# Order of the first loads, of the weight copies and of the first hidden products in a four-layer fp32 transformer kernel

## The edit

x is loaded in two halves of 512 KB, behind wk and wq, each with its own semaphore. The broadcast row constants come in two transfers: the first 256 columns (b_proj) behind w0a, the other 2048 columns behind w1b. TensorE centres wq directly behind wk, its filler is 7 products and not 14 + 6, and H.0.0 and H.0.1 are made in two column halves of 256 tokens, the halves of the first pair first. ScalarE copies w0a, w0b, w1a and w1b between the steps of the linear attention; GpSimd takes the fourth rstd (S.0.3) before it adds biases, and bdiff later. VectorE's order follows these.

```diff
-HEAT = (14, 4, 4, 4, 6, 4, 6, 4, 4, 4, 4, 4)
+HEAT = (7, 4, 4, 4, 6, 4, 6, 4, 4, 4, 4, 4)
...
 
 
 PE_ORDER = """
-heat.0 wc.wk T.0.0 T.0.1 heat.4 K.0 wc.wq T.0.2 T.0.3 K.1 q.0 ks.0 K.2 q.1 ks.1 K.3 q.2 ks.2 X.0 ks.3 X.1 X.2 X.3 q.3
-vk OT.0 OT.1 M OT.2 pr.0 pr.1 pr.2 OT.3 T.1.0 T.1.1 pr.3 H.0.0 H.0.1 H.0.2 T.1.2 H.0.3 H.1.0 H.1.1 H.1.2 T.1.3 H.1.3
-Y.0.0 Y.0.1 H.2.0 H.2.1 H.2.2 Y.1.0 Y.1.1 fs H.2.3 H.3.0 ws H.3.1 H.3.2 vt.0 Y.2.0 H.3.3 Y.2.1 Y.3.0 Y.3.1 G.0 vt.1
-G.1 RW.0 G.2 G.3 RW.1 kb.0 kb.1 RW.2 kb.2 s.0 s.1 heat.10 RW.3 t.0 t.1 U.0 U.1 o.0 o.1 heat.1 heat.5 T.3.0 T.3.1
-heat.2 h3.0 h3.1 h3.2 h3.3 y3.0 y3.1 y3.2 y3.3
+heat.0 wc.wk wc.wq T.0.0 T.0.1 K.0 T.0.2 T.0.3 K.1 q.0 ks.0 K.2 K.3 ks.1 q.1 X.0 ks.2 ks.3 q.2 X.1 X.2 X.3 q.3 vk OT.0
+M OT.1 pr.0 pr.1 OT.2 OT.3 pr.2 T.1.0 pr.3 T.1.1 H.0.0.0 H.0.1.0 H.0.0.1 H.0.1.1 H.0.2 H.0.3 H.1.0 H.1.1 H.1.2 H.1.3
+T.1.2 Y.0.0 T.1.3 Y.0.1 H.2.0 H.2.1 H.2.2 Y.1.0 Y.1.1 fs H.2.3 H.3.0 ws H.3.1 H.3.2 vt.0 Y.2.0 H.3.3 Y.2.1 Y.3.0 Y.3.1
+G.0 vt.1 G.1 RW.0 G.2 G.3 RW.1 kb.0 kb.1 RW.2 kb.2 s.0 s.1 heat.10 RW.3 t.0 t.1 U.0 U.1 o.0 o.1 heat.1 heat.5 T.3.0
+T.3.1 heat.2 h3.0 h3.1 h3.2 h3.3 y3.0 y3.1 y3.2 y3.3
 """
 ACT_ORDER = """
-pre.gelu T.0.0 W.wk T.0.1 K.0 W.wq R.0.0 T.0.2 T.0.3 K.1 q.0 K.2 R.0.1 q.1 K.3 R.0.2 q.2 R.0.3 W.w0a xk q.3 OT.0 OT.1
-M W.w1a W.w1b OT.2 W.w0b fa.0 N.1.0 OT.3 N.1.1 T.1.0 T.1.1 H.0.0 N.1.2 H.0.1 T.1.2 H.0.2 fa.1 H.0.3 N.1.3 H.1.0 H.1.1
-fa.2 fa.3 T.1.3 W.wo3 H.1.2 H.1.3 W.wo0 H.2.0 H.2.1 H.2.2 pre.exp W.k H.2.3 W.wo1 H.3.0 ws H.3.1 H.3.2 N.2.1 R.2.0
-R.2.1 vt.0 H.3.3 W.wo2 N.2.2 vt.1 R.2.2 N.2.3 R.2.3 evG sx s.0 s.1 t.0 t.1 evR U.0 U.1 N.3.0 T.3.0 N.3.1 T.3.1 h3.0
-pre.gelu h3.1 h3.2 h3.3
+pre.gelu W.wk T.0.0 W.wq T.0.1 K.0 T.0.2 T.0.3 K.1 q.0 W.w0a R.0.0 K.2 K.3 R.0.1 q.1 W.w0b R.0.2 R.0.3 q.2 xk W.w1a
+q.3 W.w1b OT.0 M OT.1 OT.2 OT.3 N.1.0 N.1.1 T.1.0 T.1.1 fa.0 fa.1 H.0.0 H.0.1 H.0.2 N.1.2 H.0.3 H.1.0 H.1.1 W.wo3
+T.1.2 N.1.3 fa.2 H.1.2 T.1.3 fa.3 H.1.3 W.wo0 H.2.0 H.2.1 H.2.2 W.k H.2.3 pre.exp W.wo1 H.3.0 ws H.3.1 H.3.2 N.2.1
+R.2.0 R.2.1 vt.0 H.3.3 W.wo2 N.2.2 vt.1 R.2.2 N.2.3 R.2.3 evG sx s.0 s.1 pre.gelu t.0 t.1 evR U.0 U.1 N.3.0 T.3.0
+N.3.1 T.3.1 h3.0 h3.1 h3.2 h3.3
 """
 DVE_ORDER = """
-S.0.0 T.0.0 lW.wk S.0.1 N.0.0 S.0.2 T.0.1 lW.wq K.0 T.0.2 S.0.3 N.0.1 N.0.2 T.0.3 K.1 K.2 lR.0.0 N.0.3 K.3 lD.0 nd.0
-lD.1 lN.0 nd.1 xk lD.2 nd.2 vk lD.3 M nd.3 pr.0 S.1.0 pr.1 S.1.1 pr.2 T.1.0 T.1.1 S.1.2 pr.3 lW.w0b.0 S.1.3 lW.w1a.1
-lH.0.0 lH.0.1 mk.0 lH.0.2 mk.1 lH.0.3 lH.1.0 mk.2 T.1.2 mb.0 Y.0.0 lH.1.1 T.1.3 mb.1 lH.1.2 lH.1.3 lH.2.0 mb.2 Y.0.1
+lW.wk S.0.0 T.0.0 lW.wq T.0.1 S.0.1 S.0.2 K.0 N.0.0 T.0.2 T.0.3 K.1 S.0.3 N.0.1 N.0.2 K.2 lR.0.0 K.3 N.0.3 lD.0 lD.1
+nd.0 lW.w0b.0 nd.1 lN.0 lD.2 xk nd.2 vk lD.3 lW.w1a.1 M nd.3 pr.0 S.1.0 pr.1 S.1.1 pr.2 T.1.0 T.1.1 pr.3 S.1.2 lH.0.0
+S.1.3 lH.0.1 lH.0.2 lH.0.3 lH.1.0 mk.0 mb.0 T.1.2 mk.1 mb.1 T.1.3 Y.0.0 lH.1.1 lH.1.2 mk.2 lH.1.3 lH.2.0 mb.2 Y.0.1
 Y.1.0 S.2.0 lH.2.1 lH.2.2 N.2.0 lH.2.3 Y.1.1 fs S.2.1 ft.0 mk.3 lH.3.0 lH.3.1 Y.2.0 lH.3.2 lW.wo3 lH.3.3 mb.3 Y.2.1
 Y.3.0 S.2.2 Y.3.1 S.2.3 lR.2.2 lR.2.3 ft.1 evG kb.0 ft.2 lsx ft.3 kb.1 kb.2 s.0 s.1 p.0 ft.4 p.1 evR pb.0 pb.1 wb.0
 ft.5 wb.1 o.0 S.3.0 o.1 S.3.1 T.3.0 T.3.1 ft.6 ft.7 h3.0 lg.0 h3.1 lg.1 h3.2 lg.2 h3.3 lg.3 y3.3
 """
 POOL_ORDER = """
-S.0.0 S.0.1 S.0.2 B.0.1 B.0.2 bdiff S.0.3 lR.0.1 lR.0.2 lR.0.3 lN.1 B.0.0 lN.2 lW.w0a.1 B.0.3 lN.3 lW.w1b.0 S.1.0
-S.1.1 lW.w0a.0 lW.w1b.1 lW.w0b.1 S.1.2 B.1.0 lW.w1a.0 B.1.1 S.1.3 B.1.3 B.1.2 wf S.2.0 lW.wo0 S.2.1 lW.k.1 lR.2.1
-lW.k.0 lR.2.0 S.2.2 B.2.0 S.2.3 lW.wo1 lW.wo2 S.3.0 S.3.1 B.3.0
+S.0.0 S.0.1 S.0.2 S.0.3 B.0.1 B.0.2 lR.0.1 lR.0.2 lR.0.3 B.0.0 lW.w0a.1 lN.1 lN.2 lW.w1b.0 lN.3 S.1.0 S.1.1 lW.w0a.0
+bdiff B.0.3 lW.w1b.1 lW.w0b.1 lW.w1a.0 S.1.2 S.1.3 B.1.0 B.1.1 B.1.3 B.1.2 wf S.2.0 lW.wo0 S.2.1 lW.k.1 lR.2.1 lW.k.0
+lR.2.0 S.2.2 B.2.0 S.2.3 lW.wo1 lW.wo2 S.3.0 S.3.1 B.3.0
 """
...
             def load(k, src):
                 sp.dma_start(raw[k][:], src).then_inc(w_in[k], 16)
 
+            def load_x(h):
+                ts = slice(h * TB // 2, (h + 1) * TB // 2)
+                sp.dma_start(x[:, ts, :], x_in[:, ts, :]).then_inc(x_in_s[h], 16)
+
             load("wk", wk)
-            sp.dma_start(x[:], x_in).then_inc(x_in_s, 16)
             load("wq", wq)
+            load_x(0)
+            load_x(1)
             sp.dma_start(cols[:], columns[:, P:]).then_inc(cols_in, 16)
             load("wv", wv)
             load("proj", wproj)
-            sp.dma_start(rowc[:], rows.partition_broadcast(P)).then_inc(rows_in, 16)
-            for k, src in (("w0a", w0a), ("w0b", w0b), ("w1a", w1a), ("w1b", w1b)):
+            load("w0a", w0a)
+            sp.dma_start(rowc[:, 0:C], rows[0:C].partition_broadcast(P)).then_inc(bproj_in, 16)
+            for k, src in (("w0b", w0b), ("w1a", w1a), ("w1b", w1b)):
                 load(k, src)
+            sp.dma_start(rowc[:, C:], rows[C:].partition_broadcast(P)).then_inc(rows_in, 16)
             sp.dma_start(f1raw[:], f1).then_inc(f_in, 16)
             sp.dma_start(f2raw[:], f2).then_inc(f_in, 16)
 
                 elif kind == "B":
 
                     k, p = at
-                    pool.wait_ge(rows_in, 16)
                     if k == 0:
+                        pool.wait_ge(bproj_in, 16)
                         pool.wait_ge(xT_filled, turn(("T", 0, p)) + 1)
+                    else:
+                        pool.wait_ge(rows_in, 16)
                     pool.wait_ge(xn_ready, norm(k, OWN - 1 if k == 3 else p) + 1)
                     xs = x[:, 2 * p:2 * p + 2, :]
                     bias = row[{0: "bproj", 1: "b1b", 2: "bo", 3: "fb2"}[k]].rearrange("p (a c) -> p a c", a=1)
                     n = norm(k, p)
 
                     if k == 0:
-                        dve.wait_ge(x_in_s, 16)
+                        dve.wait_ge(x_in_s[p // 2], 16)
                     elif k == 1:
                         dve.wait_ge(x1_added, p + 1)
                     elif k == 2:
                     turn_free(pe, j)
                     pe.wait_ge(ident_set, 1)
                     if kind == "T" and at[0] == 0:
-                        pe.wait_ge(x_in_s, 16)
+                        pe.wait_ge(x_in_s[at[1] // 2], 16)
                         src = x[:, 2 * at[1]:2 * at[1] + 2, :]
                     elif kind == "T":
                         pe.wait_ge(xn_ready, norm(*at) + 1)
                     last.then_inc(pr_filled, 1)
                 elif kind == "H":
 
-                    u, f = at
+                    u, f = at[:2]
                     g, i, w = u // 2, FT * u + f, ("w0a", "w1a")[u % 2]
-                    for p in (2 * g, 2 * g + 1):
+                    pairs = (2 * g, 2 * g + 1) if len(at) == 2 else (2 * g + at[2],)
+                    for p in pairs:
                         pe.wait_ge(xT_lo, turned(("T", 1, p)))
                     pe.wait_ge(w_lo[w], 2)
                     pe.wait_ge(m_ready, CH)
                         pe.wait_ge(h_lo[(i - HB) % FT], (i - HB) // FT + 1)
                     if i % HB >= 2:
                         pe.wait_ge(x1_added, PAIRS)
-                    fs, ts, terms = slice(f * P, (f + 1) * P), slice(g * G, (g + 1) * G), []
+                    fs, terms = slice(f * P, (f + 1) * P), []
+                    ts = slice(pairs[0] * 2 * P, (pairs[-1] + 1) * 2 * P)
+                    dst = ps[:, 2 + i % HB, ts.start - g * G:ts.stop - g * G]
                     for c in range(CH):
                         terms += three(wh[w][:, c, fs], wl[w][:, c, fs], xTh[:, c, ts], xTl[:, c, ts])
-                    product(ps[:, 2 + i % HB, :], terms).then_inc(h_filled, 1)
+                    last = product(dst, terms)
+                    if pairs[-1] == 2 * g + 1:
+                        last.then_inc(h_filled, 1)
                 elif kind == "Y":
                     u, q = at
                     w = ("w0b", "w1b")[u % 2]
```

More of the change, by code:

```diff
@@ L234, in transformer @@
         ps = ctx.enter_context(nc.psum_tensor("ps", [P, 8, 512], F32))
-        x_in_s, ident_set = sem("x_loaded"), sem("identity_set")
-        cols_in, rows_in = sem("columns_loaded"), sem("rows_loaded")
+        x_in_s, ident_set = [sem(f"x_loaded{h}") for h in range(2)], sem("identity_set")
+        cols_in, bproj_in, rows_in = sem("columns_loaded"), sem("bproj_loaded"), sem("rows_loaded")
         WEIGHTS = ("wk", "wq", "wv", "proj", "w0a", "w0b", "w1a", "w1b", "k", "q", "v", "bv")
```

## The computation

```python
x = x + _L0_attn_ref(_layernorm(x), w_qkv, w_proj, b_proj)           # x: 2 x 1024 x 256
x = x + _L0_ffn_ref(_layernorm(x), Wg, W0a, b0a, W0b, b0b, W1a, b1a, W1b, b1b)
x = x + _L1_attn_ref(_layernorm(x), Wq, bq, Wk, bk, Wv, bv, Wo, bo)
x = x + _L1_ffn_ref(_layernorm(x), w1, b1, w2, b2)

# _L0_attn_ref
q, k, v = relu(x @ Wq.T), relu(x @ Wk.T), x @ Wv.T                    # 8 heads of 32
out = (v k^T) q / (sum_n(k) . q + EPS)
return out @ w_proj.T + b_proj
# _L0_ffn_ref
h0 = gelu(x @ W0a.T + b0a); out0 = h0 @ W0b.T + b0b
h1 = relu(x @ W1a.T + b1a); out1 = h1 @ W1b.T + b1b
return out0 * mask0 + out1 * (1.0 - mask0)                            # mask0 from x @ Wg.T
```

## Where the time went without the edit

| what | us |
|---|---|
| median of 3 runs (145.02, 145.29, 156.79) | 145.29 |
| the profiled execution | 145.8 |
| its span, slowest core | 144.1 |
| TensorE busy in it | 135.2 |
| VectorE busy | 105.6 |
| ScalarE busy | 80.1 |
| GpSimd busy | 71.0 |

### Profiler output for the unedited kernel

The page is one execution under the profiler, slowest core; times in us unless marked ns, Lnnn a source line. Parts: engine busy times, 40 slices in busy tenths (PEclk is TensorE's granted clock), DMA queues, the critical chain, the costliest instruction groups (busy, mean ns, idle before and its releaser), DMA issues.

```text
span 144.1 us, 2512 instructions; the slowest of 8 cores (142.0 to 144.1 us)
## 1 busy us (share of the span) xinstructions
PE 135.2 (94%) x838; PEld 119.8 (83%) x838; DVE 105.6 (73%) x243; ACT 80.1 (56%) x150; POOL 71.0 (49%) x90
## 2 busy tenths in 40 slices
PE   6989999999994999999899999999999999996992
PEld 5868999999773888899699789999898897883991
DVE  2039783899792699499979998985393959972982
ACT  4024875934769079999794889405514004606830
POOL 4014249638899797449935457908970000036000
PEclk9999999999999599999999999999999999999999
DMA  4999999910000069990000000000000000000002
GB/s 105 214 293 176 200 320 361 382 55 2 0 0 2 0 223 330 258 287 1 0 0 5 0 2 0 0 5 0 0 0 0 5 0 0 0 0 2 2 5 73
DMA packets 2893, 11.91 MB, mean 83 GB/s; under 512 B 320, under 2 KB 704, under 8 KB 2240
## 3 DMA queue, kind: packets, MB, share of 16 engines
q1 hardware_dynamic: 2880, 11.74, 27.9%
HBM read 11.48 MB, written 0.26 MB: 81 GB/s over the span
## 4 chain that ended last, share of the span: by engine, by line
PE 50%; DMA 11%; DVE 11%; POOL 10%; ACT 8%; issue 6%; SPq 2%; ACTq 0%; DVEq 0%; POOLq 0%
PE ps L918 30%; DMA rowc<-in_rows 11%; PE ps L1123 6%; PE ps L1107 4%; PE ps L927 4%; PE ps L1212 2%; POOL x L530 2%; DVE x L787 2%; POOL rstd L508 2%; ACT xn L396 2%; ACT hh L606 2%; ACT ps L607 2%; SPq L444 2%; PE ps L963 1%; POOL w1a_l L357 1%
## 5 line engine op out<-in xcount | busy, mean ns | idle before, releaser
L502 POOL TENSOR_SCALAR vare<-mv 128x2 f32<-128x2 f32 (+1 forms) x14 | 3.3, 239 | 43.8 <-DVE mv L706 43.6
L530 POOL TENSOR_TENSOR x<-x,rowc 128x512 f32<-128x512 f32 x10 | 13.2, 1328 | 8.1 <-DMA rowc<-in_rows 4.5
L396 ACT ACTIVATE xn<-x,shift,rstd 128x256 f32<-128x256 f32 x16 | 8.9, 600 | 14.0 <-POOL shift L514 14.0
L606 ACT ACTIVATE hh<-ps,cols 128x512 fp32r<-128x512 f32 x16 | 11.1, 696 | 7.8 <-PE ps L918 7.5
L701 DVE BATCH_NORM_STATS2 stats<-x 128x6 f32<-128x256 f32 x26 | 9.8, 416 | 7.4 <-DMA x<-in_x 7.2
L942 PE MATMUL ps<-ones 128*128 128x512 f32 x36 | 11.6, 472 | 1.3 <-DVE ones L679 1.3
L373 DVE TENSOR_TENSOR hl<-ps,hh 128x512 fp32r<-128x512 f32 x16 | 10.6, 682 | 2.1 <-ACT ps L607 2.1
L715 DVE TENSOR_TENSOR xTl<-ps,xTh 128x512 fp32r<-128x512 f32 (+1 forms) x10 | 6.3, 631 | 6.1 <-ACT xTh L566 6.1
L607 ACT ACTIVATE ps<-ps,cols 128x512 f32<-128x512 f32 x16 | 10.7, 669 | 0.0
L566 ACT ACTIVATE xTh<-ps 128x512 fp32r<-128x512 f32 (+1 forms) x10 | 5.4, 552 | 9.3 <-PE ps L963 9.3
L942 PEld LDWEIGHTS ps<-ones 128*128 128x128 f32 x36 | 7.9, 230 | 3.0 <-DVE ones L679 1.3
(11 more groups left out here) (210 smaller groups left out, 456.7 us busy)
## 6 DMA issues: line engine op xcount, KB each, us to landing
wo_raw<-in_wo SPq DMA_DIRECT2D x1, 2048.0 KB, 10.1
rowc<-in_rows SPq DMA_DIRECT2D x1, 1152.0 KB, 15.7
x<-in_x SPq DMA_DIRECT2D x1, 1024.0 KB, 7.8
f1raw<-in_f SPq DMA_DIRECT2D x1, 1024.0 KB, 20.3
f2raw<-in_f SPq DMA_DIRECT2D x1, 1024.0 KB, 22.1
w0a_raw<-in_w0a SPq DMA_DIRECT2D x1, 512.0 KB, 16.2
w0b_raw<-in_w0b SPq DMA_DIRECT2D x1, 512.0 KB, 16.5
w1a_raw<-in_w1a SPq DMA_DIRECT2D x1, 512.0 KB, 17.2
```

The source lines that it names most:

```text
L396: last = eng.activation(xn[:, slot(k, p), i, :], x[:, t, :], ACT.Identity, bias=shift[:, n % 4, i:i + 1], scale=rstd[:, n % 4, i:i + 1])
L530: nc.gpsimd.tensor_tensor(xs, xs, bias.to_broadcast([P, 2, C]), ALU.add).then_inc(biased, 1)
L606: nc.scalar.activation(hh[e][:, f, :], bank, func, bias=bias)
```

## Forecast, written ahead of the run

TensorE was taken as the limit, full after 70 us. Start 3 us plus middle 1.9 us made 4.9, less about 0.9 given back, 4.0: 145.3 - 4.0 = 141.3 us, range 139.2 to 143.8.

## On the chip

Change in run time: +4.6%.

The changed kernel takes 152.44 us (median of 4 runs) against 145.81 us for the kernel before on the same chip: ratio 1.0464, 95% interval 1.0374 to 1.0554. One of the four runs of each kernel (161.74 and 156.79 us) was in a slower state that is no part of the change; the medians hold it, the ratio does not. The profiled execution took 152.75 us, its slowest core 150.9 us; the spans of the other cores are 148.6 to 150.2 us, against 142.0 to 143.7 us (slowest 144.1) before.

What follows compares the result with a forecast made beforehand.

Steps and rivals of the forecast that it cites:

- Time won before 70 us: On TensorE, full after 70 us: time won earlier reaches the end unless another engine becomes the limit.
- The 0.9 us: Deduction of about 0.9 us from the 4.9 us gain for ScalarE's evictions and the earlier transfer of wo.
- The start: Weights centred while x lands, filler gone, first half of x about 1 us sooner: K.1 about 3 us sooner.
- the broadcast was not to eat the 3 us: Row statistics: fourth rstd ahead of bias additions and a small early broadcast part keep the start's 3 us.
- The middle: TensorE, 41 to 55 us: half of 3.8 us (2.05 idle, 1.75 of clock) won back, 1.9 us.
- the forecast 4.9: Sum of the gains at the start, 3 us, and in the middle, 1.9 us, before the deduction.
- The strongest way to the other side: ScalarE and VectorE limit 50 to 70 us, absorbing the gain; TensorE longer at half clock at start: 146.0 us.

## Review

### Why the prediction was wrong

The main cause of the loss: the change put a mask item of VectorE (the third pair's two gated products and two comparisons) directly ahead of the low part of the last hidden product of the second expert, at the time at which GpSimd adds up the weight wo in 2.4 us steps (the fold of wo). Those VectorE instructions were held until GpSimd's step ended: a gated product took 2.50 us there instead of 0.42. TensorE stood idle for 4.74 us and then ran 5.6 us at half clock. With GpSimd's fold cut to an eighth (the other columns left out) and every order kept, the changed kernel took 145.58 us instead of 152.44; the same cut in the kernel before moved it from 145.90 to 145.21 us only. The gain that was forecast was missed as well: without the meeting the changed kernel is level with the kernel before (145.69 us) and not at 141.3 us.

How the 6.8 us between the two profiled spans (150.9 and 144.1) come about, from the starts on TensorE: at the end of the third hidden product of the next group, the changed kernel is 1.2 us ahead (70.94 against 72.14). The wait of 4.74 us puts it 3.5 us behind. The 48 products behind it take 75.68 to 83.99 = 8.31 us where they took 72.14 to 77.89 = 5.75, which makes 6.1 us. At 91.29 against 84.48 it is 6.8 us, 0.55 of which is a wait for ScalarE, and there it stays to the end. That last wait goes, by ScalarE's timeline, with the move of the exp table load: it now stands at 87.06, between evictions that TensorE needs, where it used to fill a pause of ScalarE at 73.59; no run moved it alone. The lead of 1.2 us is that of one slowest core over the other; over all eight cores the last product ahead of the wait starts at 70.1 us on average, against 70.7 before.

Point by point:

- Time won before 70 us was to reach the end unless another engine becomes the limit, and 0.9 us were taken off for what the other engines give back. This is the step that failed: it took the exception for small. From 62 to 70.7 us VectorE was busy 8.46 of 8.7 us in the kernel before, and part of that was waiting, since an instruction held back by GpSimd counts as busy: its two masked biases in the fold (the second just behind this stretch, at 71.47) took 3.02 and 2.14 us, and 0.87 each with the fold cut. The 0.9 us stood for ScalarE's evictions and wo's transfer; what the new order of VectorE and the unchanged fold of GpSimd would do to each other was not in the sum. It is worth 6.9 us in the new order and 0.7 us in the old one.
- The start was to bring 3 us by the K product of the second pair. It brought 0.9 (14.67 against 15.60). The first half of x was to land 1 us sooner; it landed 9 us after its issue and later than the whole of x had: over the eight cores the transposes start at 9.58 to 10.78 us, against 8.14 to 9.65 before. On the slowest core the halves landed 8.9 and 9.7 us after their issue, the whole of x 7.8 us before. Halving the transfer and putting 256 KB ahead of it did not bring half of it sooner; why the halves took that long was not tried. The rest of the step held: the centring of wq and the second filler are out of the way.
- With the fourth rstd (of the row statistics) ahead of the bias additions, the broadcast was not to eat the 3 us. The broadcast left the chain, as said. But the lead was partly eaten by the same mechanism in small: low parts that VectorE makes from two SBUF tensors took 1.79, 1.57 and 1.67 us beside GpSimd's additions and subtractions, where the first of them took 0.78 us in the kernel before, and TensorE waited 1.0 us at 24.27 and 0.89 us at 38.40 behind them.
- The middle was to bring 1.9 us, half of the idle time and of the lost clock. On the slowest core both went: TensorE's idle time from 41 to 48 us fell from 2.05 to 0.33 us, and the clock from 41 to 55 us was 1.00 instead of 0.89 and 0.86. But only three of the eight cores had that lower clock before (1, 5 and 7), and in the changed kernel three cores (1, 2 and 4) had one at the start instead: 0.50 to 0.57 from 12 to 15 us, where every core had 1.00 before. With the fold cut, the slowest core (144.1 us, the others at most 143.3) is the one that has it, at 0.50, and the second expert's output products start there at 71.44 us, against 71.55 on the slowest core of the kernel before with the same cut: 0.1 us is left of the forecast 4.9. In the changed kernel as it is, the hidden products of the slowest core start 0.95 us sooner (48.02 against 48.97).
- The strongest way to the other side was put at 146.0 us: the gain absorbed by ScalarE and VectorE from 50 to 70 us, and TensorE longer at half clock at the start. VectorE was the right engine, and the half clock at the start did come on some cores; but there was no term for a wait made longer, nor for the half clock behind one. With TensorE's gap filled by 18 filler products the clock stayed at 1.00 and the kernel took 150.74 us, so the clock is worth 1.7 us of the loss.

Moving the mask items back, and nothing else, gave 148.78 us and not the old time: with the new arrival times, other instructions of VectorE met GpSimd's additions (3.87 us instead of 0.87, 1.28 instead of 0.17), and TensorE waited 1.97 and 1.31 us. And in the kernel before, moving that one mask item directly ahead of the same low part made 149.61 us of 145.69, the held-back instruction being the masked bias ahead of it. The cause is the meeting, not one item's place. What each of the other parts of the change is worth alone (halved x, shorter filler, split broadcast, early copies, column halves) was not run, nor which of them brings the half clock at the start; together, with the fold cut, they are between nothing and a loss of about 0.6 us.

### What to carry to other kernels

Where VectorE and GpSimd both work in SBUF (the on-chip memory that the engines share), an order of one is only good beside the order of the other: before moving an item, lay the two timelines side by side, and keep VectorE items with two SBUF operands that TensorE waits for out of GpSimd's long steps. Such an order was not built here; the runs show only what the meetings cost. Compare an instruction's time with its shortest in the same trace; a 0.42 us instruction that takes 2.5 us is a wait that the busy share hides. A wait of TensorE is priced with the products at half clock behind it. And the slowest core sets the time: a gain read on it alone (the clock from 41 to 55 us) can be one that most cores do not have to give.

### What the runs showed of the hardware

- VectorE's instructions with two SBUF inputs, and also small tensor_scalar instructions in SBUF, were held until GpSimd's running instruction ended, where GpSimd's had started first: 2.50 us for a product of 0.42, 1.10 and 1.28 us for a comparison of 0.17 on 2 columns. Instructions with one input in PSUM were not (a low part of a hidden product, with one input in PSUM, took 0.69 us at 71.42 beside the fold's last step in the kernel before with one mask item moved), nor were the row statistics, which read one SBUF tensor. From the changed kernel's VectorE timeline:

```profile
10.67 0.75 DVE L710 BATCH_NORM_STATS2 stats<-x 128x6 f32<-128x256 f32 x2 [2.07 <-DMA x<-in_x]
...
52.65 0.74 DVE L710 BATCH_NORM_STATS2 stats<-x 128x6 f32<-128x256 f32 x2
```

  They took the same with GpSimd idle (10.67) and beside its subtraction of 51.87 to 53.18 us. The Trainium skill, "SBUF — State Buffer", section "Who interferes with whom", says that a VectorE instruction with two SBUF inputs contends with a GpSimd instruction that reads SBUF, that tensor_scalar may do so through a mode that uses both ports, and that one side blocks fully for the whole instruction. By that rule, the traces agree: the held instructions end with GpSimd's steps, at 73.32 and 74.46 us against 73.0 and 74.45.
- Whether a pair of masked biases started 0.22 us before a GpSimd step or together with it moved the wait from one step to two (3.02 to 5.19 us): such waits jump, they do not grow evenly.
- With seven filler products ahead of the weights instead of fourteen, and 1.59 us of waiting for x, core 1 of the changed kernel shows the half clock at the start, too:

```profile
9.00:12.00 3.00, 1.78 (x13) 1.51 (x13) 1.83 (x6) 1.46 (x3) 0.95 (x2) 0.95 1.02 344
12.00:15.00 3.00, 3.00 (x15) 3.00 (x15) 2.85 (x10) 1.02 (x4) 0.83 (x2) 0.50 0.96 256
```

  So do cores 2 and 4 (0.52 and 0.57 in the second window), and one or two cores each of the kernels with the masks moved back, with the fold cut and with the gap filled; there it is the slowest core. The slowest core of the changed kernel's own profile was at 1.00 in this stretch after a wait of 1.82 us, so this is not part of the 6.8 us told above.
